# Layer norms of one stage, reworked from step by step over all tokens to block by block

**Trace summary.** How to read it: one execution, slowest core, us unless ns; L and a number is a source line. 1 busy time by engine, 2 the same in 40 slices (tenths; PEclk the granted TensorE clock), 3 DMA queues, 4 the chain that set the end, 5 groups by cost and what they waited for, 6 DMA issues and landing times. The chain is left out here.

```text
span 5624.1 us, 70473 instructions
## 1 busy us (share of the span) xinstructions
PE 4490.3 (80%) x25730; PEld 1822.3 (32%) x25730; DVE 3735.0 (66%) x6102; ACT 2192.7 (39%) x3298; POOL 1803.2 (32%) x1155
## 2 busy tenths in 40 slices
PE   5887887628799888788999899988994776667775
PEld 2222222303122235432222222224442444444442
DVE  6787887674677221246777677742234999889995
ACT  1666665202366412433555445531111333333331
POOL 1100000020000000003555455530002888778882
PEclk7999999859799999997999899988996888777777
DMA  4110110001200003242020102021005000000000
GB/s 128 26 28 17 20 28 27 0 0 47 49 15 8 21 4 105 88 149 55 20 49 20 44 16 49 20 85 38 0 28 112 9 9 8 4 11 9 9 6 20
DMA packets 198890, 193.98 MB, mean 34 GB/s; under 512 B 66540, under 2 KB 170413, under 8 KB 197931
## 3 DMA queue, kind: packets, MB, share of 16 engines
q1 hardware_dynamic: 198570, 189.77, 13.0%
HBM read 123.53 MB, written 59.89 MB: 33 GB/s over the span
## 5 line engine op out<-in xcount | busy, mean ns | idle before, releaser
L1101 ACT ACTIVATE a2e_st<-ps,fp_cols 128x512 f32<-128x512 f32 (+1 forms) x832 | 546.5, 685 | 555.5 <-PE ps L978 555.4
L778 DVE TENSOR_REDUCE a2mx_part<-ps 128x1 f32<-128x512 f32 x1088 | 581.1, 569 | 239.0 <-PE ps L760 236.4
L903 POOL TENSOR_TENSOR a2acc<-a2acc,a2e_st 128x1536 f32<-128x1536 f32 (+1 forms) x176 | 618.9, 3517 | 325.9 <-ACT a2e_st L1101 323.7
L2140 ACT ACTIVATE e_heads<-ps 128x1024 f32<-128x1024 f32 (+1 forms) x416 | 403.0, 1020 | 777.6 <-PE ps L2096 777.6
L2193 POOL TENSOR_TENSOR sum_a<-e_heads 128x1024 f32<-128x1024 f32 (+1 forms) x208 | 489.4, 2353 | 615.4 <-ACT e_heads L2140 614.8
L2197 POOL TENSOR_TENSOR sum_a<-sum_a 128x512 f32<-128x512 f32 (+5 forms) x624 | 508.9, 816 | 48.9
L786 DVE CUSTOM_DVE_ANT_0 ps<-ps,pad_row 128x512 f32<-128x512 f32 (+1 forms) x816 | 458.5, 604 | 90.8 <-PE ps L760 78.6
L2085 PE MATMUL ps<-q_heads,k_heads 96*128 96x128 bf16 (+1 forms) x3328 | 310.8, 252 | 258.1 <-ACT e_heads L2140 171.3
L978 PE MATMUL ps<-a2q_st,a2k_st 128*128 128x512 f16 (+3 forms) x1664 | 494.5, 383 | 15.2 <-issue 10.3
L2176 DVE TENSOR_TENSOR e_heads<-e_heads,ps 128x2048 f32<-128x2048 f32 (+1 forms) x208 | 475.7, 2287 | 7.2
L1003 PE MATMUL ps<-a2e_st,a2v_st 128*64 128x512 f32 (+1 forms) x1664 | 449.7, 620 | 0.0
(11 more groups left out here) (362 smaller groups left out, 6983.6 us busy)
## 6 DMA issues: line engine op xcount, KB each, us to landing
w<-in_L_ffn_w SPq DMA_DIRECT2D x16, 1024.0 KB, 7.4
a2q_st<-scr_q SPq DMA_DIRECT2D x54, 256.0 KB, 4.7
a2k_st<-scr_k SPq DMA_DIRECT2D x15, 800.5 KB, 10.9
a2v_st<-scr_v SPq DMA_DIRECT2D x5, 1664.0 KB, 18.4
scr_k<-k_part SPq DMA_DIRECT2D x32, 256.0 KB, 2.4
scr_q<-q_part SPq DMA_DIRECT2D x32, 256.0 KB, 2.4
scr_o<-a2on SPq DMA_DIRECT2D x32, 256.0 KB, 2.2
attended<-scr_o SPq DMA_DIRECT2D x4, 2048.0 KB, 20.2
```

Of the source, the lines that this page charges most:

```text
L778: last = dve.tensor_reduce(to, src, AX.X, ALU.max)
L903: eng.tensor_tensor(a, first, e_st[0:kw, t % E_SLOTS, heads_, :], ALU.add).then_inc(mine, 1)
L1101: last = act.activation(to, src, ACT.Exp, scale=exp_scale[0:kw, :])
L2140: act.activation(e_st[0:kw, u % E_SLOTS, HP * half:HP * half + HP, :], half_unit(u, half), ACT.Exp).then_inc(exp_done, 1)
```

**Timings so far.**

| what | value |
|---|---|
| time, median of 3 runs | 5629.56 us (5627.03 to 5632.2) |
| the profiled execution: its own time | 5625.82 us |
| the profiled execution: its span | 5624.1 us |
| mean granted TensorE clock, share of full speed | 0.881 |
| TensorE (PE) busy | 4490.3 us, 80% of the span |
| VectorE (DVE) busy | 3735.0 us, 66% |
| ScalarE (ACT) busy | 2192.7 us, 39% |
| GpSimd (POOL) busy | 1803.2 us, 32% |

**Reference program.**

```python
def _layernorm(x, axis=-1, eps=1e-05):
    m = jnp.mean(x, axis=axis, keepdims=True)
    v = jnp.var(x, axis=axis, keepdims=True)
    return (x - m) / jnp.sqrt(v + eps)
...
def _L1_xattn_ref(tgt, memory, ...):
    ...
    x = _ln(tgt + sa, ln1_g, ln1_b)      # (x - m) / jnp.sqrt(v + 1e-05) * g + b
    ...
    x = _ln(x + ca, ln2_g, ln2_b)
    ff = jax.nn.relu(x @ lin1_w.T + lin1_b) @ lin2_w.T + lin2_b
    return _ln(x + ff, ln3_g, ln3_b)

def _L1_ffn_ref(x, ln_g, ln_b, attn_w, attn_b, ...):
    ...
    x_attn = _layernorm(x_flat, ln_g, ln_b) @ attn_w + attn_b + x_flat
    ...
...
    x = x + jnp.tanh(g_xattn[0]) * _L0_xattn_ref(_layernorm(x, axis=-1), ctx_1024, ctx_1024, mask_BxS2_ik0, L0_xattn_Wq, L0_xattn_Wk, L0_xattn_Wv)
    x = x + jnp.tanh(g_ffn[0]) * _L0_ffn_ref(_layernorm(x, axis=-1), L0_ffn_w_gate, L0_ffn_w_up, L0_ffn_w_down)
    ...
    x = x + jnp.tanh(g_xattn[3]) * _L3_xattn_ref(_layernorm(x, axis=-1), ctx_1024, ctx_1024, L3_xattn_Wq, L3_xattn_Wk, L3_xattn_Wv, L3_xattn_Wo)
    x = x + jnp.tanh(g_ffn[3]) * _L3_ffn_ref(_layernorm(x, axis=-1), L3_ffn_ternary_weight, L3_ffn_bias, L3_ffn_act_scale)
```

**Patch.**

`layer_norm` is rewritten around a new class, `BlockNorm`. Each block of 512 tokens has its own variance, root, reciprocal and spread: the variances of its four groups of 128 tokens go to the four groups of 32 partitions of one bank, 128 columns wide, so root and reciprocal are executed four times on 128 x 128 instead of once on 128 x 512. Subtraction and scaling take both feature groups in one VectorE operation, 128 x 1024 with the bank read twice. Gain and shift move from VectorE (two operations 128 x 2048) to ScalarE (eight operations 128 x 512). The order on each engine is fixed by the program: each engine works on block b+2's first steps between later steps of blocks b and b-1. Banks and the tiles of squares, roots and reciprocals have two slots. The calls of `layer_norm` and `normalise_and_project` stay as they are.

```diff
--- before.py
+++ after.py
@@ -138,18 +138,105 @@
                                fill=1.0, base=0, pattern=[[-32, TB], [0, P]], channel_multiplier=1).then_inc(built, 1)
 
 
+class BlockNorm:
+
+
+    SEMS = ("mean_ready", "centered", "squared", "var_ready", "std_ready", "rstd_ready", "spread", "scaled", "shifted")
+    MEAN, VAR, SPREAD = 0, 2, 4
+
+    def __init__(self, nc, held, src, dst, gain=None, shift=None):
+        self.src, self.dst, self.gain, self.shift = src, dst, gain, shift
+        self.sq = tile(nc, held, "ln_sq", [P, 2, DC, TW])
+        self.std = tile(nc, held, "ln_std", [P, 2, P])
+        self.rstd = tile(nc, held, "ln_rstd", [P, 2, P])
+
+    def cols(self, b):
+        return slice(b * TW, (b + 1) * TW)
+
+    def both(self, t):
+
+        return t.rearrange("p (c t) -> p c t", c=1).to_broadcast([P, DC, TW])
+
+    def mean(self, pe, C, sems, b):
+        mean_ready, centered, *_ = sems
+        if b >= 2:
+            pe.wait_ge(centered, b - 1)
+        for c in range(DC):
+            last = pe.matmul(C.bank(self.MEAN + b % 2), C.mean_w[:, :], self.src[:, c, self.cols(b)],
+                             start=c == 0, stop=c == DC - 1)
+        last.then_inc(mean_ready, 1)
+
+    def variance(self, pe, C, sems, b):
+
+        _, _, squared, var_ready, std_ready, *_ = sems
+        pe.wait_ge(squared, b + 1)
+        if b >= 2:
+            pe.wait_ge(std_ready, b - 1)
+        for c in range(DC):
+            for j in range(TW // P):
+                last = pe.matmul(C.ps[32 * j:32 * j + 32, self.VAR + b % 2, 0:P], C.mean_w[:, 0:32],
+                                 self.sq[:, b % 2, c, j * P:(j + 1) * P], start=c == 0, stop=c == DC - 1)
+        last.then_inc(var_ready, 1)
+
+    def spread_out(self, pe, C, sems, b):
+        rstd_ready, spread, scaled = sems[5:8]
+        pe.wait_ge(rstd_ready, b + 1)
+        if b >= 2:
+            pe.wait_ge(scaled, b - 1)
+        for j in range(TW // P):
+            last = pe.matmul(C.ps[:, self.SPREAD + b % 2, j * P:(j + 1) * P], C.pick_block[:, j, :], self.rstd[:, b % 2, :],
+                             start=j == 0, stop=j == TW // P - 1, skip_group_check=True)
+        last.then_inc(spread, 1)
+
+    def center(self, dve, C, sems, b):
+        mean_ready, centered, *_ = sems
+        dve.wait_ge(mean_ready, b + 1)
+        dve.tensor_tensor(self.dst[:, :, self.cols(b)], self.src[:, :, self.cols(b)],
+                          self.both(C.bank(self.MEAN + b % 2)), ALU.subtract).then_inc(centered, 1)
+
+    def invert(self, dve, sems, b):
+        std_ready, rstd_ready, spread = sems[4:7]
+        dve.wait_ge(std_ready, b + 1)
+        if b >= 2:
+            dve.wait_ge(spread, b - 1)
+        dve.reciprocal(self.rstd[:, b % 2, :], self.std[:, b % 2, :]).then_inc(rstd_ready, 1)
+
+    def scale(self, dve, C, sems, b):
+        centered, squared, spread, scaled = sems[1], sems[2], sems[6], sems[7]
+        x = self.dst[:, :, self.cols(b)]
+        dve.wait_ge(centered, b + 1)
+        dve.wait_ge(squared, b + 1)
+        dve.wait_ge(spread, b + 1)
+        dve.tensor_tensor(x, x, self.both(C.bank(self.SPREAD + b % 2)), ALU.mult).then_inc(scaled, 1)
+
+    def square(self, act, sems, b):
+        _, centered, squared, var_ready, *_ = sems
+        act.wait_ge(centered, b + 1)
+        if b >= 2:
+            act.wait_ge(var_ready, b - 1)
+        act.activation(self.sq[:, b % 2, :, :], self.dst[:, :, self.cols(b)], ACT.Square).then_inc(squared, 1)
+
+    def root(self, act, C, sems, b):
+        var_ready, std_ready, rstd_ready = sems[3:6]
+        act.wait_ge(var_ready, b + 1)
+        if b >= 2:
+            act.wait_ge(rstd_ready, b - 1)
+        act.activation(self.std[:, b % 2, :], C.ps[:, self.VAR + b % 2, 0:P], ACT.Sqrt, bias=C.eps[:, :]).then_inc(std_ready, 1)
+
+    def apply_gain(self, act, sems, b):
+        scaled, shifted = sems[7:9]
+        act.wait_ge(scaled, b + 1)
+        for c in range(DC):
+            x = self.dst[:, c, self.cols(b)]
+            act.activation(x, x, ACT.Identity, scale=self.gain[:, c:c + 1], bias=self.shift[:, c:c + 1]).then_inc(shifted, 1)
+
+
 def layer_norm(nc, C, src, dst, gain=None, shift=None, loads=()):
 
 
     with ExitStack() as held:
-        sq = tile(nc, held, "ln_sq", [P, DC, T], F32)
-        std = tile(nc, held, "ln_std", [P, TW], F32)
-        rstd = tile(nc, held, "ln_rstd", [P, TW], F32)
-        with phase(nc, "mean_ready", "centered", "squared", "var_ready", "std_ready", "rstd_ready",
-                   "spread", "scaled", "weights_in") as (
-                block, mean_ready, centered, squared, var_ready, std_ready, rstd_ready, spread, scaled, weights_in):
-            VAR = TB
-
+        N = BlockNorm(nc, held, src, dst, gain, shift)
+        with phase(nc, "weights_in", *BlockNorm.SEMS) as (block, weights_in, *sems):
             if loads:
                 @block.sync
                 def _(sp):
@@ -159,52 +246,40 @@
 
             @block.tensor
             def _(pe):
+                N.mean(pe, C, sems, 0)
+                N.mean(pe, C, sems, 1)
                 for b in range(TB):
-                    for c in range(DC):
-                        last = pe.matmul(C.bank(b), C.mean_w[:, :], src[:, c, b * TW:(b + 1) * TW],
-                                         start=c == 0, stop=c == DC - 1)
-                    last.then_inc(mean_ready, 1)
-
-                for b in range(TB):
-                    pe.wait_ge(squared, b + 1)
-                    for c in range(DC):
-                        last = pe.matmul(C.ps[32 * b:32 * b + 32, VAR, :], C.mean_w[:, 0:32],
-                                         sq[:, c, b * TW:(b + 1) * TW], start=c == 0, stop=c == DC - 1)
-                last.then_inc(var_ready, 1)
-                pe.wait_ge(rstd_ready, 1)
-                for b in range(TB):
-                    pe.matmul(C.bank(b), C.pick_block[:, b, :], rstd[:, :], start=True, stop=True).then_inc(spread, 1)
+                    N.variance(pe, C, sems, b)
+                    if b + 2 < TB:
+                        N.mean(pe, C, sems, b + 2)
+                    if b:
+                        N.spread_out(pe, C, sems, b - 1)
+                N.spread_out(pe, C, sems, TB - 1)
 
             @block.vector
             def _(dve):
+                N.center(dve, C, sems, 0)
+                N.center(dve, C, sems, 1)
                 for b in range(TB):
-                    dve.wait_ge(mean_ready, b + 1)
-                    for c in range(DC):
-                        t = slice(b * TW, (b + 1) * TW)
-                        last = dve.tensor_tensor(dst[:, c, t], src[:, c, t], C.bank(b), ALU.subtract)
-                    last.then_inc(centered, 1)
-                dve.wait_ge(std_ready, 1)
-                dve.reciprocal(rstd[:, :], std[:, :]).then_inc(rstd_ready, 1)
-                dve.wait_ge(centered, TB)
-                for b in range(TB):
-                    dve.wait_ge(spread, b + 1)
-                    for c in range(DC):
-                        t = slice(b * TW, (b + 1) * TW)
-                        dve.tensor_tensor(dst[:, c, t], dst[:, c, t], C.bank(b), ALU.mult).then_inc(scaled, 1)
-                if gain is not None:
-                    for c in range(DC):
-                        dve.wait_ge(scaled, TB * DC)
-                        dve.tensor_scalar(dst[:, c, :], dst[:, c, :], gain[:, c:c + 1], shift[:, c:c + 1],
-                                          ALU.mult, ALU.add)
+                    N.invert(dve, sems, b)
+                    if b + 2 < TB:
+                        N.center(dve, C, sems, b + 2)
+                    if b:
+                        N.scale(dve, C, sems, b - 1)
+                N.scale(dve, C, sems, TB - 1)
 
             @block.scalar
             def _(act):
+                N.square(act, sems, 0)
+                N.square(act, sems, 1)
                 for b in range(TB):
-                    act.wait_ge(centered, b + 1)
-                    t = slice(b * TW, (b + 1) * TW)
-                    act.activation(sq[:, :, t], dst[:, :, t], ACT.Square).then_inc(squared, 1)
-                act.wait_ge(var_ready, 1)
-                act.activation(std[:, :], C.bank(VAR), ACT.Sqrt, bias=C.eps[:, :]).then_inc(std_ready, 1)
+                    N.root(act, C, sems, b)
+                    if b + 2 < TB:
+                        N.square(act, sems, b + 2)
+                    if gain is not None and b:
+                        N.apply_gain(act, sems, b - 1)
+                if gain is not None:
+                    N.apply_gain(act, sems, TB - 1)
 
 
 def load(nc, *pairs):
```

**After the run.** New time over old: 0.9975, so close to no change.

| | before | after |
|---|---|---|
| time, median of 10 runs each | 5628.3 us | 5614.14 us (5609.29 to 5617.7) |
| ratio to before, 95% interval | | 0.9975 [0.9966, 0.9985] |
| span of the profiled execution | 5624.1 us | 5608.4 us |

The kernel became faster by 14.2 us, 0.25%. The spans of the two traces differ by 15.7 us.

What follows compares the result with a forecast made beforehand. Each norm was taken as its own phase, bounded by its chain of operations across engines. Four plain norms saving 1.0 us each, the fifth 2.3, less 2.2 for gain norms, gave 4 us less: 5625 us, range 5610 to 5638.

Steps and rivals of the forecast that it cites:

- The chain: Plain norm, second block's subtraction to last scaling: 15.9 us of operations plus handoffs make 16.7, before 19.0, 2.3 less.
- handoffs: Passing work between engines along a plain norm's chain: about 0.8 us, added to 15.9 us of operations.
- the norm it had shown: A plain norm, second subtraction at 977.43 to last scaling's end at 996.42: 19.0 us, with a 3.35 us reciprocal.
- the table load: ScalarE's load before a norm's first root, 1.28 us, formerly hidden behind variances, now delaying that root; five loads expected.
- The spread: Last block's spread on the chain, before the last scaling: estimated 1.7 us; 7.1 less 5.0 for four scalings leaves 2.1.
- the forecast's 6.3: Saving expected over the five plain norms: four save 1.0 us each, the fifth 2.3.
- The forecast's strongest way to slower: Spread-out matmuls run more at TensorE's lower clock, each norm 4 us longer, kernel 5658 us; chance of slower 0.16.
- The norms with gain: Three norms: 2.6 us leave VectorE, but gain on ScalarE precedes the next root; each 0.3 us longer, 1.6 with load.
- every microsecond of each norm: Each of eight norms is its own phase, no other stage running until its last scaling, so every microsecond counts.

**Why the prediction held in range and direction, and where its steps were wrong.**

The forecast was 5625 us, a gain of 4, with 0.57 on the same time and 0.27 on faster. Measured was 5614.1, a gain of 14.2 us or 0.25%: inside the range of 5610 to 5638, and 3.5 times the gain. That it fell inside is in part luck. The norms alone gave 20.5 us, which would have made about 5608, below the range; 4.8 us were given back in stretches that the forecast did not look at.

The main cause of the gain is that the plain norms shortened by 17.6 us in total (121.2 to 103.7 us), because the sums of squares, root and reciprocal come in quarters, one for each block: the first root no longer waits for the sums of all four blocks, and the first spread and scaling follow a reciprocal of 0.95 us and not one of 3.35. With these quarters alone, all steps in the old order, the plain norms were already 12.9 us shorter at about the same granted clock of TensorE (0.79 to 0.92, before 0.82 to 0.93). Of these, 4.8 us are the first root's wait, 1.6 the shorter first root, and 4.1 lie behind the start of the first reciprocal; 2.4 came before the last subtraction ended, most in two norms where TensorE had more of the full clock there. Interleaving the blocks added 4.7, with more of the full clock (0.87 to 1.00): at 1.00 in both orders, one norm took 18.76 us in the old order and 18.58 in the new. VectorE's wider operations, 128 x 1024, are in all these runs, and no run takes them apart from the quarters.

- **The chain was right, its handoffs were mis-sized.** The forecast listed the operations of the chain in the norm it had shown and added 0.8 us for handoffs, the table load on top: 18.0 us from the second subtraction on. Measured were 16.30. The rows of its operations add up to 16.6 us (five 1024-wide 5.92, squares 3.18, load 1.28, roots 1.07, reciprocals 3.79, wait for the last spread 1.35), so handoffs add nothing and rows overlap by 0.3 in all: a subtraction is recorded from 983.40 while the reciprocal before it on VectorE ends at 983.49. The spread was put at 1.7 us, though the forecast's own reading left 2.1, and took 1.35. This is 1.7 us for a norm (1.1 handoffs, 0.35 spread, 0.2 the rest), over five plain norms some 8.5 of the 11.3 by which their 17.6 exceeded the forecast's 6.3. On ScalarE the page "ScalarE: Activation LUTs" of the Trainium skill (What ACT_TABLE_LOAD costs) has the same: back-to-back ACTIVATEs overlap by about 93 ns; here a root began at 985.56 and the square before it ended at 985.66.

- **One norm stood for all.** The norm shown was one of two plain norms with the shortest tail, 7.1 us from the reciprocal to the end; in the other three it was 7.5 to 8.1, as their first spreads ran at the lower of TensorE's two levels (1.2 and 2.4 GHz): a granted clock of 0.86 before and 1.00 after in the second norm, which went from 23.6 to 20.0 us. Four extra matmuls that keep TensorE busy during the reciprocal brought the old norm's clock to 1.00 and its time to 21.7, the five plain norms down by 7.2 us, and the kernel to 0.9986 [0.9977, 0.9995] of before. So the clock alone does not make the 17.6 us. The forecast's strongest way to slower, spreads at the lower clock, did not happen in plain norms: their granted clock was 0.87 to 1.00, more than the 0.82 to 0.93 of before.

- **The table load** did come onto the chain as forecast: from the second subtraction to the end a norm with a load took 16.30 us and one without 14.88, 1.4 apart for a load of 1.28. The same page and section of the Trainium skill count a switch of tables as 1283 ns of load and 1380 of drain, 2.66 us in total; here the load agrees and the drain is not seen, as the load starts 0.01 us after the square before it and the root 0.02 us after the load.

- **The norms with gain** were forecast to become 0.3 to 1.6 us longer and became 0.3 to 1.7 shorter. The reason was right: on ScalarE the gain does hold back the next root. Its price was too small, 2.6 us by the forecast's own figures (0.3 longer where a plain norm was to be 2.3 shorter) for the 3.35 measured; but the norm that it is added to was forecast too long, as in the plain ones. With gain and shift back on VectorE and the rest kept, each of these norms took 3.35 us less (26.0 to 22.65, 24.6 to 21.2) and the kernel 0.9961 [0.9947, 0.9974] of before, 5603.3 us. Here the lower clock did strike: with gain on ScalarE TensorE waited 2.19 us for a reciprocal and then took 2.08 us for a spread of 1.16, at a granted clock of 0.50.

- **Loads in a norm's phase were left out.** The forecast counted every microsecond of each norm as one of the kernel. In the norm of the mixture of experts 5.35 MB of weights are loaded during the phase, and the engine that issues the loads waits for the last of them until the phase ends. The norm became 3.0 us shorter and its phase did not: the next phase began 5.2 us behind the last scaling instead of 1.9. With a third of these loads waited for two phases later it began 1.15 us behind. That the whole kernel gains by this is not shown: that run took 5610.4 us, the changed kernel's profiled execution 5610.2, and the lead of 3.7 us at the end of the mixture was gone in the attention behind it, at a lower granted clock (0.79 against 0.86).

In sum, the norms gave 20.5 us and not 4. Of the 4.8 us given back, 3.2 lie where the loads end the phase and 1.6 in small differences of other stretches, which no run explains.

**What to carry to other kernels.**

In a phase that nothing else overlaps, look for the steps that all blocks share: here a root that waited for the sums of every block, and a reciprocal of 3.35 us, in which TensorE idled and behind which its clock was lower. Cut into one piece for each block the reciprocal costs VectorE a little more (four of 0.95), and the first block's tail need not wait for the others. Then check for each phase what ends it, a wait for loads included, before adding up what its compute saves; and do not move work to an idle engine when it would stand there, in program order, ahead of something that the critical chain waits for.

**What the runs showed of the hardware.**

The cost of handing work from engine to engine in such a chain was small: 0.03 to 0.06 us from one engine's end to the next one's start (VectorE to ScalarE 0.04, ScalarE to VectorE 0.03, either to TensorE 0.05 to 0.06), 0.14 from the modelled end of TensorE's last spread to the scaling, and on the same engine the next operation's row begins 0.09 us before the last one ends. From the end of the last block's square to its root were 1.99 us in the second norm of the kernel before, with the sums as two matmuls of 512 columns into one group of 32 partitions, and 0.76 in the changed kernel, with eight of 128 columns into four such groups, both at a granted clock of 1.00.

TensorE kept a granted clock of 1.00 through a norm in which it idled up to 1.48 us between groups of matmuls (the fourth, in the old order), and ran a spread at 0.50 behind an idle time of 2.18 us (the fourth, with gain on ScalarE). The fall need not come at once: in the old order's second norm the spreads right behind 2.11 us of idle time still ran at 1.00, and the last spread, which began 5.4 us after those, at 0.50. The page "TensorE: Matmul & The Clock Gate" of the Trainium skill (Part 1: The HAM clock gate (the "warmup" mystery)) has it that the clock follows how busy the engine has lately been; these cases agree.
